# Last two experts in another block order, and four batches of the final norm among their steps

## What was changed

The blocks of the last two experts run as (expert, block) 14/0, 14/1, 15/0, 15/1, 14/2, 14/3, 15/2, 15/3 instead of 14/0, 14/1, 15/0, 14/2, 15/1, 14/3, 15/2, 15/3. ScalarE and VectorE take the squares of batches 0 to 3 (before: 0 and 1) and VectorE the additions of batches 0 and 1 (before: none) among steps 5 to 7; GpSimd takes the powers of batches 0 to 3 among its last indirect DMAs. The stores of batches 2 and 3 are issued ahead of the loads of batches 6 and 7. ScalarE's share of each batch's four squares changes too.

```diff
--- before.py
+++ after.py
@@ -81,7 +81,7 @@
 HALF = T // 2
 
 
-LAST_ORDER = [(0, 0), (0, 1)] + [x for k in range(2, NK) for x in ((1, k - 2), (0, k))] + [(1, NK - 2), (1, NK - 1)]
+LAST_ORDER = [(s, k + i) for k in range(0, NK, 2) for s in range(2) for i in range(2)]
 
 
 def _last(n):
@@ -237,7 +237,7 @@
     hid_hi = [sb(f"hid_hi{s}", [P, FB, T], F32R) for s in range(2)]
     hid_lo = [sb(f"hid_lo{s}", [P, FB, T], F32R) for s in range(2)]
     yrow = [sb(f"yrow{s}", [P, NK, D]) for s in range(2)]
-    ACT_SQUARES = [2] * (B // 2) + [3] * (B // 2)
+    ACT_SQUARES = [2, 2, 2, 4, 3, 3, 2, 2]
     DVE_SQUARES = [NT - n for n in ACT_SQUARES]
     square_v, square_a = ([sb(f"square_{n}{s}", [P, D]) for s in range(2)] for n in "va")
 
@@ -477,8 +477,10 @@
         store_out(0)
         store_out(1)
         load_sums(2)
+        store_out(2)
+        store_out(3)
         load_sums(3)
-        for b in range(2, B):
+        for b in range(4, B):
             store_out(b)
         sp.wait_ge(stored, 16 * B)
 
@@ -616,10 +618,13 @@
         for n in range(2 * NK):
             le, ls, k = _last(n)
             add_rows(le, ls, k, rowT[:, le, :], NK * (E - 2) + n + 1)
-            if n == 5:
+            if n == 4:
                 scalars_fin(0)
                 scalars_fin(1)
-        for b in range(2, B):
+            if n == 5:
+                scalars_fin(2)
+                scalars_fin(3)
+        for b in range(4, B):
             scalars_fin(b)
 
 
@@ -1258,13 +1263,17 @@
         for n in range(1, 2 * NK):
             last_silu_of(n)
             if n == 6:
-                squares(0)
+                squares(1)
+            if n == 7:
+                squares(3)
             last_weigh(n - 1)
             last_round(n)
+            if n == 5:
+                squares(0)
             if n == 6:
-                squares(1)
+                squares(2)
         last_weigh(2 * NK - 1)
-        for b in range(2, B):
+        for b in range(4, B):
             squares(b)
 
 
@@ -1680,14 +1689,20 @@
         for n in range(1, 2 * NK):
             last_hidden(n)
             if n == 6:
+                add_x1(0)
+            if n == 7:
+                add_x1(1)
+            last_split(n)
+            if n == 5:
                 squares(0)
-            last_split(n)
+                squares(1)
             if n == 6:
-                squares(1)
-        add_x1(0)
-        add_x1(1)
-        squares(2)
-        for b in range(3, B):
+                squares(2)
+                squares(3)
+        add_x1(2)
+        add_x1(3)
+        squares(4)
+        for b in range(5, B):
             squares(b)
             add_x1(b - 1)
         add_x1(B - 1)
```

## The computation

```python
def reference(x, ...):                       # x: 8 x 512 x 256, float32
    x = x + layernorm(conv_mixer(layernorm(x)))
    h = layernorm(x)
    probs = softmax((silu(h @ router_w1) @ router_w2).T, axis=tokens)   # 16 experts
    weights, idx = top_k(probs, 64)          # each expert takes 64 tokens of each batch
    weights = weights / (weights.sum(-1) + 1e-9)
    rows = h[idx]
    out = (silu(rows @ w1) * (rows @ w2)) @ w3
    y = zeros.at[idx].add(out * weights)     # scatter-add by token
    return x + layernorm(y)
```

## Baseline

| what | before |
|---|---|
| median of 3 runs | 560.49 us (560.16 to 561.39) |
| profiled execution, its own time | 562.43 us |
| its span in the trace | 560.6 us |
| TensorE busy | 518.0 us, 92% |
| VectorE, ScalarE, GpSimd busy | 68%, 54%, 45% |
| granted TensorE clock, mean | 0.976 |
| down product of the last block ends | 537.1 us |
| scale and power of one batch on GpSimd (L612, L614) | about 0.2 + 1.1 us |

### Its profile

The page is one execution under the profiler, slowest core; times in us unless marked ns, Lnnn a source line. Parts: engine busy times, 40 slices in busy tenths (PEclk is TensorE's granted clock), DMA queues, the critical chain, the costliest instruction groups (busy, mean ns, idle before and its releaser), DMA issues.

```text
span 560.6 us, 11499 instructions
## 1 busy us (share of the span) xinstructions
PE 518.0 (92%) x4098; PEld 457.8 (82%) x4098; DVE 379.4 (68%) x809; ACT 300.1 (54%) x576; POOL 249.9 (45%) x247
## 2 busy tenths in 40 slices
PE   7999999999999997879999999999999999999920
PEld 6788899888899885568888998889988899898810
DVE  4988545437777896866966678666786667873465
ACT  3555555455766764524665655656556555563432
POOL 1244000002222222656086666866668666684354
PEclk9999999999999999989999999999999999999975
DMA  9416788622444347316375557755677455643588
GB/s 245 131 38 160 194 243 239 188 78 75 141 124 133 113 136 223 112 57 206 113 178 114 114 170 179 176 106 121 169 178 175 105 122 169 178 53 43 138 219 300
DMA packets 64648, 83.41 MB, mean 149 GB/s; under 512 B 9824, under 2 KB 51680, under 8 KB 63584
## 3 DMA queue, kind: packets, MB, share of 16 engines
q1 hardware_dynamic: 51648, 65.30, 37.9%
q0 software_dynamic: 12288, 16.79, 17.2%
q10 hardware_dynamic: 672, 0.79, 0.5%
HBM read 60.44 MB, written 21.36 MB: 146 GB/s over the span
## 4 chain that ended last, share of the span: by engine, by line
PE 82%; DVE 8%; DMA 3%; issue 2%; ACT 2%; POOL 1%; POOLq 0%; DVEq 0%; ACTq 0%
PE ps L636 52%; PE ps L748 10%; PE ps L783 9%; PE ps L881 2%; PE ps L772 2%; PE ps L802 2%; DMA ffn_sum<-yrow,rowT 1%; PE ps L794 1%; DVE bn L1279 1%; PE ps L810 1%; DMA stage<-ffn_sum 1%; PE ps L646 1%; DVE idx L1456 1%; PE ps L659 1%; DVE zw L1454 1%
## 5 line engine op out<-in xcount | busy, mean ns | idle before, releaser
L590 POOL DMA_INDIRECT ffn_sum<-yrow,sidx x48 | 78.8, 1641 | 46.8 <-ACT yrow L1186 39.2
L636 PE MATMUL ps<-rT_hi,w_hi 128*128 128x512 f32 (+1 forms) x232 | 89.2, 384 | 1.6 <-DVE hid L1604 0.8
L636 PE MATMUL ps<-rT_lo,w_hi 128*128 128x512 f32 (+1 forms) x232 | 88.7, 382 | 0.0
L636 PE MATMUL ps<-rT_hi,w_lo 128*128 128x512 f32 (+1 forms) x232 | 88.6, 382 | 0.0
L1604 DVE TENSOR_TENSOR hid<-ps,silu 128x512 f32<-128x512 f32 x56 | 38.7, 691 | 69.0 <-PE ps L636 58.4
L636 PE MATMUL ps<-w_hi,hid_hi 128*128 128x256 f32 x256 | 73.6, 288 | 1.4 <-DVE hid_lo L1651 1.4
L636 PE MATMUL ps<-w_lo,hid_hi 128*128 128x256 f32 x256 | 72.4, 283 | 0.0
L636 PE MATMUL ps<-w_hi,hid_lo 128*128 128x256 f32 x256 | 72.4, 283 | 0.0
L582 POOL DMA_INDIRECT stage<-ffn_tokens,gidx x48 | 53.8, 1120 | 21.1 <-issue 11.0
L783 PE MATMUL ps<-woutT,zw 128*128 128x256 f32 x256 | 60.2, 380 | 0.3 <-DVE zw L1412 0.3
L1172 ACT ACTIVATE silu<-ps 128x512 f32<-128x512 f32 x56 | 33.5, 598 | 42.0 <-PE ps L636 42.0
(11 more groups left out here) (176 smaller groups left out, 1105.4 us busy)
## 6 DMA issues: line engine op xcount, KB each, us to landing
stage<-in_L_ffn_w SPq DMA_DIRECT2D x48, 512.0 KB, 5.1
x_region<-hankel_rows SPq DMA_DIRECT2D x16, 512.0 KB, 4.5
x_region<-in_L_attn_x SPq DMA_DIRECT2D x8, 512.0 KB, 4.4
x_region<-hankel_rows SPq DMA_DIRECT2D x32, 128.0 KB, 4.7
zw<-in_L_attn_x SPq DMA_DIRECT2D x16, 256.0 KB, 3.0
ffn_sum<-zeros SPq DMA_DIRECT2D x16, 256.0 KB, 2.8
ffn_tokens<-zw SPq DMA_DIRECT2D x16, 256.0 KB, 2.2
stage<-ffn_sum SPq DMA_DIRECT2D x8, 512.0 KB, 5.1
```

Of the source, the lines that this page charges most:

```text
L590: pool.indirect_dma_start(out=acc_dram, out_offset=bass.IndirectOffsetOnAxis(ap=numbers[:, k:k + 1], axis=0), in_=yrow[s][:, k, :], in_off ...
L636: op = pe.matmul(o, a, m, start=n == 0, stop=n == len(todo) - 1)
```

## Timing with the edit

Run time stayed within half a per cent, up by 0.27%.

| what | before | changed |
|---|---|---|
| median of 22 runs each, taken together | 561.14 us | 562.62 us |
| ratio, 95% interval | | 1.0027 (1.0014 to 1.0040) |
| span of the profiled execution | 560.6 us | 562.9 us |
| from the issue of step 3's scatter-add to the end of the span | 39.5 us | 41.4 us |

The changed kernel is slower by 0.27%, about 1.5 us. The eight steps of the last two experts are counted from 0, so step 3 is the fourth; its scatter-add (GpSimd's indirect DMA that adds a block's rows to `ffn_sum`) is issued at 521.08 us before and at 521.46 us after. These 0.38 us stand between the two traces already at step 0's scatter-add (507.22 and 507.60 us), ahead of anything that the change moves; in one such stretch, from 200 to 300 us, the granted clock was 0.97 before and 0.95 after.

What follows compares the result with a forecast made beforehand. TensorE was taken to bound the kernel up to the last expert rows, then a chain of latencies; shorter last loads and one square less start the last additions near 552.3 instead of 553.83: -1.5 us, 560.5 to 559.0 us, range 557.6 to 561.0.

Steps and rivals of the forecast that it cites:

- The last loads lose the company of the stores and take 0.5 to 1 us less: Kernel's end: loads of 6 and 7, without stores of 2 and 3 beside them, gain about 0.5 and 1 us.
- The work fits into the last steps, as the loads of 2 and 3 go out 4.6 us earlier and land by 530 us: Last steps: batch 1's additions (about 1.6 us) fill VectorE's gap; squares of 2 and 3 find ScalarE idle.
- The last scatter-add is issued at the same time and takes its 7.6 us again: Behind TensorE's last block: last scatter-add issued at 538.5 us again, its 7.6 us kept beside stores of 2 and 3.
- The loads of 4 and 5, no longer behind the stores of 0 and 1, land 2 us earlier: Before the last loads: batches 4 and 5 land some 2 us earlier, their additions over before batch 6 lands.
- One square less of ScalarE saves 0.4 us: After the last loads: one ScalarE square less for each of batches 6 and 7 saves 0.4 us.
- The last store takes 3.3 us: Kernel's very end, after VectorE's last eight additions (3.45 us): the last store still takes 3.3 us.
- The sum is 1.5 us: Whole kernel: last additions begin near 552.3 instead of 553.83 us, so -1.5 us, 560.5 to 559.0 us.
- The strongest rival in the prediction: Kernel's end: early stores delay last scatter-add and loads by 3 us, batch 1's additions late; 562.0 us; slower 0.13.

## Looking back

### Why the prediction was wrong

The forecast was 1.5 us faster (559.0 us); the change made the kernel 0.27% slower (1.0014 to 1.0040), 562.62 against 561.14 us. The main cause: with the stores of batches 2 and 3 issued ahead of them, the loads of the last two batches are issued into a queue that is still full, and the load of batch 6, which the end of the kernel waits for, takes 6.59 us instead of 4.44. With these stores put back behind the loads it took 4.29 us. With the early stores put into the kernel before, with only some of VectorE's last squares and additions moved so that they could go out, it took 5.89 us, and the whole kernel was slower by 0.19% (0.03% to 0.35%).

In what follows the last eight steps are counted from 0, the scatter-add is GpSimd's indirect DMA that adds a block's rows to `ffn_sum`, and delays are counted from the issue of step 3's scatter-add.

Point by point:

- *The last loads lose the company of the stores and take 0.5 to 1 us less.* This step failed, and it set the sign. It took the full DMA stretch at the end of the kernel before as the thing that made the last load long. But that stretch, at 385 GB/s, began at about 551 us, when the load of batch 6 had landed (550.55): in the microsecond behind the load's issue the DMA moved 72 and then 10 GB/s. The stores it was to be relieved of were issued behind it, and with both stores right behind it this load took 4.1 to 4.4 us in four kernels. Moved ahead, the stores were still moving when the load was issued (they landed 2.9 and 4.2 us later): from 546.57 to 553.16 us the DMA moved 370 GB/s on average, against 183 GB/s under the same load before. With one or both stores ahead it took 5.9 to 6.6 us, in four kernels too. That stores queued ahead lengthen a load agrees with the Trainium skill, "DMA: Bandwidth & Descriptors", section "Queues, rings and completion order", by which the DMAs that SyncE issues go through one ring on each DMA engine, whose descriptors are consumed in ring order. The forecast's sum had no term for it.
- *The work fits into the last steps, as the loads of 2 and 3 go out 4.6 us earlier and land by 530 us.* They did not: they landed at 531.06 and 533.13. They went out only 2.9 us earlier. The scatter-add that now releases them, step 3's, runs beside the loads of batches 0 and 1 and took 5.39 us, where the one that released them before took 3.67; and the load of batch 3 took 5.86 us beside that of batch 2. ScalarE runs in order, so its four squares of batch 3 (533.15 to 534.86) stood before the last rounding, and TensorE's last product ended 1.0 us later. VectorE waited in order too: its last hidden product began at 533.15, when batch 3 had landed, though all four squares of that batch are ScalarE's. Of the 1.0 us, TensorE's longer wait ahead of the product is 0.5. The late product met a lower clock besides, which is another 0.3: from 534.0 to 538.6 us, about that product's end, the granted clock was 0.89 on average where it was 1.00 before; the last of its matmuls took 0.41 us where those ahead took 0.28, and the twelve took 2.03 us instead of 1.71.
- *The last scatter-add is issued at the same time and takes its 7.6 us again.* Issued 1.0 us late, it took 6.68 us, so it landed only 0.1 us later than before. The size of this term was off by 0.9 us in the kernel's favour. The gain that was to be had there was eaten by the late TensorE: with the squares, powers and one addition put back behind the last step, the last scatter-add was issued 1.0 us earlier and landed 1.1 us earlier than in the changed kernel.
- *The loads of 4 and 5, no longer behind the stores of 0 and 1, land 2 us earlier.* They did not: that of batch 4 landed 0.6 us earlier and that of batch 5 0.1 us later. The mechanism was there. Issued 0.4 us behind a store, the load of batch 4 took 6.16 us before, and 4.27 us in the changed kernel, where the last store had landed 2 us ahead of it. But GpSimd had the powers of 2 and 3 ahead of step 6's scatter-add, and the power of 3 waited for ScalarE's late squares; the scatter-add went out 1.4 us later and the loads 1.3 us later. The forecast saw this gain for the loads of 4 and 5 and not the same price for the loads of 6 and 7, which the stores of 2 and 3 now stand ahead of.
- *One square less of ScalarE saves 0.4 us.* From the landing of batch 6 to the start of the last eight additions it took 2.99 us instead of 3.28, so 0.3 us. VectorE now has two squares of batch 7 to do, behind batch 6's squares and batch 5's addition; the additions start only behind them, and the last power waits for them, until 556.25 us.
- *The last store takes 3.3 us.* It did. But this was no fixed term: in the changed kernel with the stores of 2 and 3 put back behind the loads it took 3.8 us from the last addition to the end, and 3.9 with the work among the steps taken away too; the DMA still moved about 385 GB/s there when the last store was issued.
- *The sum is 1.5 us.* It does not follow from its terms. Before, the last eight additions waited for the power of batch 6, and on that path the forecast names 0.5 us for the load and 0.4 for the square, 0.9 in all; only with the 1 us of batch 7's load does it come near 1.5. The 559.0 us were also counted from a median of 560.49 (3 runs), where 22 runs gave 561.14.

The sum of the trace: +0.1 us to the issue of the load of batch 6, +2.15 us for that load, -0.3 us from its landing to the end make the 1.9 us. The work put among the steps explains hardly any loss against the kernel before, since the quicker scatter-add paid for it, but it explains a missing gain: with the stores behind the loads, taking the squares, powers and one addition away from the steps as well shortened the stretch from step 3's scatter-add to the end from 39.8 to 38.4 us (39.5 before) and brought the ratio to the kernel before from 1.0013 to 0.9982. The intervals of these ratios reach about 0.2% to either side and overlap; the split between the two causes rests on the traces, each of one execution, of eight kernels: the load of batch 6 is short in the four with no early store and long in the four with one or two.

The strongest rival in the prediction named early stores that hold back the last scatter-add, and late additions, as the way to 562.0 us. Its time was near, its place was not, so its nearness is luck: the scatter-add took 6.68 us, less than before, the stores held the load behind it, and the last split waited for ScalarE's rounding, not for the additions.

What stays open: why one store ahead (6.57 us, one trace) costs the load as much as two (6.59 us). That store landed about 2.5 us after the load's issue, the second of the two about 4 us after it. The delay is thus not in proportion to the bytes ahead. With one store ahead the other was issued right behind the loads, and the DMA rate fell to 123 GB/s for a while after the first had landed; no run here tells whether the two have to do with each other.

### What to carry to other kernels

In these kernels a load on the critical path was long or short by what was in its queue when it was issued, not by how full the queue was later. So read the DMA rate in fine slices around the issue, and let stores that nobody waits for go behind a load that the end waits for, even if the last store then takes 0.5 us longer, as here. Work put in front of an in-order engine's critical instruction needs its own inputs there with room to spare; price the transfer that brings them by the row of that very transfer beside its own neighbours (step 3's scatter-add took 5.3 us before), not by a step with other neighbours (3.7 us) or the median (3.8 us).

### What the runs showed of the hardware

- An accumulating indirect DMA of 128 rows took 3.7 to 3.9 us in the steps with no 512 KB transfer beside it (steps 0 to 2), and 5.1 to 7.6 us where two 512 KB loads were issued within 1.2 us of it, in all eight kernels.
- The 512 KB load of batch 6 took 4.1 to 4.4 us where the queue ran empty as it was issued (0 to 43 GB/s from 0.5 to 1 us behind the issue, in four kernels), with two stores issued right behind it, but 5.9 to 6.6 us behind one or two stores that had not landed (371 to 389 GB/s there, in four kernels).
- Where TensorE waited longer ahead of the last product, its clock fell as well. In the changed kernel, in the one with the stores behind and in the one with one store ahead it stood still for 1.9 us, and the clock fell from 2.4 to 1.2 GHz within the twelve matmuls (after eight of them in the changed kernel, after five with the stores behind), which took 2.03, 2.31 and 2.08 us. In the five others it stood still for 1.4 us, and the clock held: 1.70 to 1.71 us.

The changed kernel's stretch from 534 us to about the end of that product (the stretch, its length, busy us and instructions of TensorE, its weight loads, VectorE, ScalarE and GpSimd, granted clock, DMA share, GB/s):
```profile
534.00:538.60 4.60, 2.57 (x16) 2.04 (x16) 4.29 (x11) 1.77 (x8) 3.10 (x4) 0.89 0.47 136
```
